# Ranking tokens per expert: high and low parts of the weights in one table of 40 rows

## The edit

The high and the low part of the turned weights stand in one table of 40 rows: the high part in rows 0 to 7, the low part in rows 32 to 39, and zeros between. The one-hot tables hold their 8 columns twice, at 0 and at 32, before they are turned. One matmul of a pick then sums over both parts. The tables are cleared by five fills in place of four subtractions. The row of weights is written twice, which takes one more linked step on VectorE.

```diff
+        TWIN = 32
+        SEEN = TWIN + E
+        hot = g.sh1_raw[:, 1, :].rearrange("p (t k c) -> p t k c", k=2, c=2 * TWIN)
+        ownT = g.spare[:, 0, :]
         hotT = g.spare[:, 2:4, :]
...
+        own2 = junk[0][:, 0:TT * 2 * TWIN].rearrange("p (t c) -> p t c", c=2 * TWIN)
...
                     for n in range(2):
                         cols = slice(n * 512, (n + 1) * 512)
-                        one = hotT[:, k, t * P:(t + 1) * P]
-                        pe.matmul(pR[u % 2][:, cols], one, ownT[0][:, cols], start=True, stop=False)
-                        mm = pe.matmul(pR[u % 2][:, cols], one, ownT[1][:, cols], start=False, stop=True)
+                        mm = pe.matmul(pR[u % 2][:, cols], hotT[:, k, t * P:(t + 1) * P], ownT[:, cols], start=True, stop=True)
...
-                    mm = pe.transpose(pR[0][0:E, t * P:(t + 1) * P], own2[:, t, :], g.ident[:, :])
+                    mm = pe.transpose(pR[0][0:SEEN, t * P:(t + 1) * P], own2[:, t, 0:SEEN], g.ident[:, :])
...
-                        mm = pe.transpose(pR[1][0:E, t * P:(t + 1) * P], hot[:, t, k, :], g.ident[:, :])
+                        mm = pe.transpose(pR[1][0:SEEN, t * P:(t + 1) * P], hot[:, t, k, 0:SEEN], g.ident[:, :])
...
-                act.wait_ge(s["blank_ok"], 4)
-                act.activation(ownT[0][0:E, :], pR[0][0:E, :], ACT.Copy).then_inc(s["ownTh_ok"], 1)
+                act.wait_ge(s["blank_ok"], 5)
+                act.activation(ownT[0:SEEN, :], pR[0][0:SEEN, :], ACT.Copy).then_inc(s["ownTh_ok"], 1)
...
-                some = g.ident[:, :].unsqueeze(1).broadcast_to([P, TT, P])
-                for table in (ownT[0][:, :], ownT[1][:, :], hotT[:, 0, :], hotT[:, 1, :]):
-                    dve.tensor_tensor(table.rearrange("p (t c) -> p t c", c=P), some, some,
-                                      ALU.subtract).then_inc(s["blank_ok"], 1)
+                for table in (g.sh1_raw[:, 1, :], junk[0][:, 0:TT * 2 * TWIN], ownT.bitcast(F32),
+                              hotT[:, 0, :].bitcast(F32), hotT[:, 1, :].bitcast(F32)):
+                    dve.memset(table, 0.0).then_inc(s["blank_ok"], 1)
                 dve.wait_ge(s["neg_ok"], 1)
...
+                dve.wait_ge(s["blank_ok"], 5)
                 for k in range(2):
-                    ins = dve.tensor_tensor(hot[:, :, k, :], iota_f[:, :].unsqueeze(1).broadcast_to([P, TT, E]),
-                                            wide(eidx[:, :, k], E), ALU.is_equal)
+                    ins = dve.tensor_tensor(twin(hot[:, :, k, :]), both(iota_f[:, :].unsqueeze(1).broadcast_to([P, TT, E])),
+                                            eidx[:, :, k].unsqueeze(2).unsqueeze(3).broadcast_to([P, TT, 2, E]), ALU.is_equal)
                 link(ins)
...
-                dve.scalar_tensor_tensor(out=own2[:, :, :], in0=any_[:, :, :], scalar=-1.0, in1=own[:, :, :],
-                                         op0=ALU.add, op1=ALU.add).then_inc(s["own_ok"], 1)
+                link(dve.tensor_scalar(any_[:, :, :], any_[:, :, :], -1.0, None, ALU.add))
+                dve.tensor_tensor(twin(own2[:, :, :]), both(any_[:, :, :]), both(own[:, :, :]),
+                                  ALU.add).then_inc(s["own_ok"], 1)
                 dve.wait_ge(s["ownTh_ok"], 1)
-                dve.tensor_tensor(ownT[1][0:E, :], pR[0][0:E, :], ownT[0][0:E, :].bitcast(F32),
+                dve.tensor_tensor(ownT[TWIN:SEEN, :], pR[0][TWIN:SEEN, :], ownT[TWIN:SEEN, :].bitcast(F32),
                                   ALU.subtract).then_inc(s["ownTl_ok"], 1)
```

More of the change, by code:

```diff
@@ L1296, in stage_ffn @@
         eidx, w2 = m.sb("eidx", [P, TT, 2]), m.sb("w2", [P, TT, 2])
-        hot, hotw = m.sb("hot", [P, TT, 2, E]), m.sb("hotw", [P, TT, 2, E])
-        any_, own, own2 = m.sb("any", [P, TT, E]), m.sb("own", [P, TT, E]), m.sb("own2", [P, TT, E])
-        ownT = (g.spare[:, 0, :], g.spare[:, 1, :])
+        hotw = m.sb("hotw", [P, TT, 2, E])
+        any_, own = m.sb("any", [P, TT, E]), m.sb("own", [P, TT, E])
+        TWIN = 32
+        SEEN = TWIN + E
+        hot = g.sh1_raw[:, 1, :].rearrange("p (t k c) -> p t k c", k=2, c=2 * TWIN)
+        ownT = g.spare[:, 0, :]
         hotT = g.spare[:, 2:4, :]
@@ L1628, in _ @@
                 act.wait_ge(s["own_turned"], 1)
-                act.wait_ge(s["blank_ok"], 4)
-                act.activation(ownT[0][0:E, :], pR[0][0:E, :], ACT.Copy).then_inc(s["ownTh_ok"], 1)
+                act.wait_ge(s["blank_ok"], 5)
+                act.activation(ownT[0:SEEN, :], pR[0][0:SEEN, :], ACT.Copy).then_inc(s["ownTh_ok"], 1)
                 for k in range(2):
                     act.wait_ge(s["hot_turned"], k + 1)
-                    act.activation(hotT[0:E, k, :], pR[1][0:E, :], ACT.Copy).then_inc(s["hotT_ok"], 1)
+                    act.activation(hotT[0:SEEN, k, :], pR[1][0:SEEN, :], ACT.Copy).then_inc(s["hotT_ok"], 1)
                 def high_of_w1(i, e):
@@ L1698, in wide, with twin, both @@
                     return a.unsqueeze(2).broadcast_to([P, TT, n])
+                def twin(a):
+                    return a.rearrange("p t (d c) -> p t d c", c=TWIN)[:, :, :, 0:E]
+                def both(a):
+                    return a.unsqueeze(2).broadcast_to([P, TT, 2, E])
                 dve.wait_ge(s["iota_ok"], 1)
                 link(dve.tensor_copy(iota_f[:, :], iota_i[:, :]))
-                some = g.ident[:, :].unsqueeze(1).broadcast_to([P, TT, P])
-                for table in (ownT[0][:, :], ownT[1][:, :], hotT[:, 0, :], hotT[:, 1, :]):
-                    dve.tensor_tensor(table.rearrange("p (t c) -> p t c", c=P), some, some,
-                                      ALU.subtract).then_inc(s["blank_ok"], 1)
+                for table in (g.sh1_raw[:, 1, :], junk[0][:, 0:TT * 2 * TWIN], ownT.bitcast(F32),
+                              hotT[:, 0, :].bitcast(F32), hotT[:, 1, :].bitcast(F32)):
+                    dve.memset(table, 0.0).then_inc(s["blank_ok"], 1)
                 dve.wait_ge(s["neg_ok"], 1)
@@ L1734, in _ @@
                 dve.tensor_copy(g.n3[:, :, D + 2:D + 4], w2[:, :, :]).then_inc(s["pay_ok"], 1)
+                dve.wait_ge(s["blank_ok"], 5)
                 for k in range(2):
-                    ins = dve.tensor_tensor(hot[:, :, k, :], iota_f[:, :].unsqueeze(1).broadcast_to([P, TT, E]),
-                                            wide(eidx[:, :, k], E), ALU.is_equal)
+                    ins = dve.tensor_tensor(twin(hot[:, :, k, :]), both(iota_f[:, :].unsqueeze(1).broadcast_to([P, TT, E])),
+                                            eidx[:, :, k].unsqueeze(2).unsqueeze(3).broadcast_to([P, TT, 2, E]), ALU.is_equal)
                 link(ins)
                 for k in range(2):
-                    ins = dve.tensor_tensor(hotw[:, :, k, :], hot[:, :, k, :], wide(w2[:, :, k], E), ALU.mult)
+                    ins = dve.tensor_tensor(hotw[:, :, k, :], hot[:, :, k, 0:E], wide(w2[:, :, k], E), ALU.mult)
                 link(ins)
-                link(dve.tensor_tensor(any_[:, :, :], hot[:, :, 0, :], hot[:, :, 1, :], ALU.add))
+                link(dve.tensor_tensor(any_[:, :, :], hot[:, :, 0, 0:E], hot[:, :, 1, 0:E], ALU.add))
                 link(dve.tensor_tensor(own[:, :, :], hotw[:, :, 0, :], hotw[:, :, 1, :], ALU.add))
-                dve.scalar_tensor_tensor(out=own2[:, :, :], in0=any_[:, :, :], scalar=-1.0, in1=own[:, :, :],
-                                         op0=ALU.add, op1=ALU.add).then_inc(s["own_ok"], 1)
+                link(dve.tensor_scalar(any_[:, :, :], any_[:, :, :], -1.0, None, ALU.add))
+                dve.tensor_tensor(twin(own2[:, :, :]), both(any_[:, :, :]), both(own[:, :, :]),
+                                  ALU.add).then_inc(s["own_ok"], 1)
                 dve.wait_ge(s["ownTh_ok"], 1)
-                dve.tensor_tensor(ownT[1][0:E, :], pR[0][0:E, :], ownT[0][0:E, :].bitcast(F32),
+                dve.tensor_tensor(ownT[TWIN:SEEN, :], pR[0][TWIN:SEEN, :], ownT[TWIN:SEEN, :].bitcast(F32),
                                   ALU.subtract).then_inc(s["ownTl_ok"], 1)
```

## What the kernel has to compute

```python
s = jax.nn.sigmoid(z) + expert_bias
logits = jnp.log(jnp.clip(s, 1e-12)) * SCALING
probs = jax.nn.softmax(logits, axis=-1)
topk_w, topk_idx = jax.lax.top_k(probs, K)                 # K = 2
topk_w = topk_w / jnp.clip(topk_w.sum(-1, keepdims=True), 1e-12)
pair_e, pair_w = topk_idx.reshape(-1), topk_w.reshape(-1)
assigned = pair_e[None, :] == jnp.arange(E)[:, None]       # E = 8
wmat = jnp.where(assigned, pair_w[None, :], -jnp.inf)
kept_w, kept_pair = jax.lax.top_k(wmat, cap)
xe = xf[pair_tok[kept_pair]]
h = jax.nn.gelu(jnp.einsum('ecd,ehd->ech', xe, fc1_w) + fc1_b[:, None, :], approximate=False)
oe = jnp.einsum('ech,edh->ecd', h, fc2_w) + fc2_b[:, None, :]
y = jnp.zeros((N, Cx), x.dtype).at[kept_tok.reshape(-1)].add((oe * kept_w[..., None]).reshape(-1, Cx))
sh = jax.nn.gelu(xf @ sh1_w.T + sh1_b, approximate=False) @ sh2_w.T + sh2_b
```

## Where the time went without the edit

| | |
|---|---|
| median of 3 runs | 644.66 us |
| profiled execution | 645.76 us, span 644.0 us |
| TensorE matmuls busy | 601.5 us (93%) |
| TensorE weight loads busy | 500.0 us (78%) |
| VectorE busy | 369.5 us (57%) |
| ScalarE busy | 380.5 us (59%) |
| GpSimd busy | 311.7 us (48%) |
| pick matmuls (two lines, 64 of them) | 25.2 us, about 0.39 us each |
| three kinds of passes of the ranks on VectorE | 13.0, 10.5 and 5.5 us |
| mean granted TensorE clock | 0.969 of full speed |

### Its profile

One profiled execution on the slowest core, in us unless ns is written; L12 is line 12 of the kernel. 1 busy time (PEld: TensorE's weight loads), 2 busy tenths in 40 slices (PEclk: granted clock), 3 DMA queues, 4 the chain that ended last, 5 costly groups with the idle time before them and its releaser, 6 DMA issues. The chain is left out here.

```text
span 644.0 us, 11036 instructions
## 1 busy us (share of the span) xinstructions
PE 601.5 (93%) x3866; PEld 500.0 (78%) x3866; DVE 369.5 (57%) x1117; ACT 380.5 (59%) x756; POOL 311.7 (48%) x216
## 2 busy tenths in 40 slices
PE   7999999999999999989999999999645999999984
PEld 6889999998999899866666666678523798898974
DVE  3455554563565457317676776763448687276871
ACT  4667666664777464328888888863334507366640
POOL 4878657966696564100000110100673474258994
PEclk9999999999999999999999999999858999999996
DMA  7947774676542500010111111602031032358623
GB/s 259 396 160 195 202 183 145 169 186 174 166 152 91 164 0 18 17 55 25 39 58 59 58 58 51 226 2 92 41 119 78 0 108 91 128 140 210 172 34 41
DMA packets 35316, 73.45 MB, mean 114 GB/s; under 512 B 4128, under 2 KB 13728, under 8 KB 34752
## 3 DMA queue, kind: packets, MB, share of 16 engines
q1 hardware_dynamic: 31552, 68.03, 34.1%
q0 software_dynamic: 3712, 4.75, 4.3%
HBM read 58.73 MB, written 14.03 MB: 113 GB/s over the span
## 5 line engine op out<-in xcount | busy, mean ns | idle before, releaser
L632 POOL TENSOR_TENSOR front_cNl<-front_rawN,front_cNh 128x1024 fp32r<-128x1024 f32 x32 | 76.5, 2394 | 33.3 <-ACT front_cNh L477 33.3
L624 POOL TENSOR_TENSOR front_cTl<-front_rawT,front_cTh 128x1024 fp32r<-128x1024 f32 x31 | 73.9, 2390 | 32.0 <-ACT front_cTh L468 32.0
L1078 ACT ACTIVATE all_lent<-all_lent,heads_negmax 128x256 f32<-128x256 f32 x128 | 63.5, 498 | 24.5 <-DVE heads_negmax L1213 24.5
L81 PE MATMUL front_pO<-front_cNh,front_pth 128*128 128x256 f32 x256 | 77.4, 302 | 0.0
L493 ACT ACTIVATE front_pth<-front_ring 128x512 fp32r<-128x512 f32 x64 | 38.1, 596 | 63.5 <-PE front_ring L285 63.1
L1213 DVE CUSTOM_DVE_ANT_0 all_lent<-heads_pS,heads_bias 128x256 f32<-128x256 f32 x128 | 46.6, 420 | 49.7 <-PE heads_pS L984 49.7
L83 PE MATMUL front_pO<-front_cNh,front_ptl 128*128 128x256 f32 x256 | 72.4, 283 | 0.0
L82 PE MATMUL front_pO<-front_cNl,front_pth 128*128 128x256 f32 x256 | 72.3, 282 | 0.0
L729 DVE TENSOR_TENSOR front_ptl<-front_ring,front_pth 128x512 fp32r<-128x512 f32 x64 | 43.9, 686 | 38.1 <-ACT front_pth L493 38.1
L1469 POOL DMA_INDIRECT out<-ffn_junk,exp_index x24 | 44.5, 1855 | 29.6 <-DVE ffn_junk L1845 24.3
L81 PE MATMUL front_pS<-front_cTh,front_qh 128*128 128x512 f32 x126 | 50.6, 402 | 1.5 <-DVE front_cTl L829 1.5
(11 more groups left out here) (274 smaller groups left out, 1706.4 us busy)
## 6 DMA issues: line engine op xcount, KB each, us to landing
front_rawT<-ctxT SPq DMA_DIRECT2D x32, 512.0 KB, 6.0
front_rawN<-ctxN SPq DMA_DIRECT2D x32, 512.0 KB, 4.3
bias_table<-front_table SPq DMA_DIRECT2D x8, 512.0 KB, 6.8
all_room<-fc SPq DMA_DIRECT2D x8, 512.0 KB, 4.0
all_small<-fc SPq DMA_DIRECT2D x8, 512.0 KB, 3.8
heads_bias<-bias_table SPq DMA_DIRECT2D x8, 384.0 KB, 3.4
places<-heads_zeros SPq DMA_DIRECT2D x8, 325.0 KB, 6.0
all_room<-places SPq DMA_DIRECT2D x8, 260.0 KB, 3.3
```

The source lines that it names most:

```text
L81: pe.matmul(out, lhs[0], rhs[0], start=start, stop=False)
L624: pool.tensor_tensor(lo, rawT[:, h % RING, :, :], hi.bitcast(F32), ALU.subtract).then_inc(s["cTl_ok"] if st else first_l[half], 1)
L632: pool.tensor_tensor(lo, rawN[:, h % RING, :, :], hi.bitcast(F32), ALU.subtract).then_inc(s["cNl_ok"], 1)
L1078: act.activation(prob[u % 2][:, a, :], prob[u % 2][:, a, :], ACT.Exp, bias=negmax[:, u % 2, a:a + 1], scale=-1.0, accum_out=sums[:, u % 2, ...
```

## Timing with the edit

Faster: a run takes 1.2% less time than it did.

The kernel after takes 636.67 us (median of 4 runs, 635.08 to 640.0) against 644.68 us before (median of 4, 642.93 to 647.95). The ratio is 0.9882, with a 95% interval of 0.9836 to 0.9928, so the change saves 8.0 us, by the interval between 4.6 and 10.6 us (644.68 x 0.0072 and x 0.0164). The profiled execution of the kernel after took 640.0 us, the slowest of its four, with a span of 638.2 us. So its trace shows 5.8 us of difference, not 8.0. Beside the experiments the kernel before ran 19 more times, with a median of 643.86 us; against that the change saves 7.2 us.

What follows compares the result with a forecast made beforehand. VectorE's serial chain was taken to bound the kernel up to the first pick, TensorE the picking stretch, with VectorE limiting its rounds afterwards. Savings 3.3 + 2.0 - 0.4 = 4.9 us gave 639.8 us, range 636.0 to 643.5.

Steps and rivals of the forecast that it cites:

- The likeliest case: Whole kernel: time within 1% of the kernel before, chance 0.64; faster by over 1% had 0.32, slower 0.04.
- TensorE's rounds turn into VectorE's rounds: Picking stretch: a 4.67 us round loses four matmuls, TensorE needs 3.75 us, VectorE 3.97 us and becomes the limit.
- The term for the ranks: Picking stretch: halved picks save 3.3 us, 2.6 us in four rounds and perhaps 0.7 us in ranks ahead and behind.
- The 0.7 us for the ranks ahead and behind: Ranks before and after the four rounds: perhaps 0.7 us saved by the halved picks.
- The clearing term: Head of the stage: five fills replacing four two-operand passes start the routing chain sooner, taken as 2.0 us.
- two cases: Clearing: chain starts 1 us sooner if fills stand behind GpSimd's addition, the whole 2.5 us if not.
- Doubled one-hots and the extra linked step: Routing chain: doubled one-hots, 40-row table and one more linked step add about 0.4 us, an estimate.
- What follows moves along: After the picks: scattered rows, fetched rows and experts hang on the two chains and move along with them.
- The way to about 646 us: Rival: doubled writes and fills wait for GpSimd, picks' gain ends as TensorE waiting; about 646 us, no separate chance given.

## Looking back

### Why the prediction was right, and which sizes were off

The forecast was 639.8 us (636.0 to 643.5), a gain of 4.9 us; 636.67 us was measured. The range held it, but near its lower edge: the gain was 1.6 times the forecast one, and that the time still lies inside is owed to the width of the range as much as to the sum. The likeliest case was put within 1%; the measured ratio of 0.9882 lies just outside that. The sum was 3.3 us for the ranks, 2.0 us for the clearing and 0.4 us lost to new work; the two traces show 5.24, 1.63 and 0.37 us, 6.5 us in all.

**The main cause of the gain is the halving of the pick matmuls.** A pick (TensorE) lays out the weights that a rank (VectorE's counting passes) counts; there are 16 of each. With the picks' matmuls put back to four and all else of the change kept, the kernel took 643.02 us against 636.67 us, the round of a shared tile and two picks went from 3.83 back to 4.67 us, and the 16 ranks from 29.66 back to 34.14 us. From the first pick to the first expert's rows it took 45.79 to 45.80 us in all three traces with four matmuls in a pick, and 40.54 to 40.56 us in all three with two, whatever else was changed: 5.24 us. Clearing by fills was worth 2.4 us alone in the kernel before (641.47 us against 643.86 us). In the changed kernel the difference between old and new clearing couldn't be resolved (637.76 us against 636.67 us).

**TensorE's rounds turn into VectorE's rounds: right.** The prediction said that a round (a shared tile and two picks, 4.67 us) would lose 0.92 us of matmuls, but that VectorE would become the limit at 3.97 us. In the kernel after, VectorE was busy 4.93 to 4.97 us of every 5, and leaving out another 0.93 us of TensorE work in each round left the round at 3.83 us and the time at 637.51 us.

**The term for the ranks was mis-sized: 3.3 us forecast, 4.48 us measured.** This is the step that missed. The four rounds themselves gave 2.8 us, where 2.6 was said, but the agreement is partly luck. The forecast took 0.65 us for each of four rounds, where its own figures give 4.67 - 3.97 = 0.70 us. And only the two middle rounds lasted 4.67 us before; they gained 0.84 us each, while the first and the last went from 4.35 to 3.82 and 3.75 us. The 0.7 us for the ranks ahead and behind was a guess; it is 0.85 ahead (first rank pass to the first addition, 9.66 to 8.81 us) and 0.81 behind (6.44 to 5.63 us). In those stretches too VectorE had idled, 0.2 to 0.3 us ahead of four of their eight ranks, waiting for a pick. The busy share put VectorE's round at 3.97 us; packed tightly it is 3.83. What fits is that records of successive passes overlap: the addition is recorded with 0.41 us after, but the next pass starts 0.33 us behind its start. Where VectorE idles between passes, nothing would hide that end, and its busy share overstates the round that it can reach; this was argued from the records and not tested by a run of its own.

**The pick ahead of the first rank wasn't counted.** The first rank pass waits for the first pick, which lost two matmuls of 0.23 us. From the pick's start to the rank pass it is 1.24 us before and 0.78 us after, 0.46 us less. Nor was the way behind the ranks, from the last places to the first expert's rows: 10.41 to 10.42 us in the three traces with four matmuls in a pick, 10.12 to 10.14 us in the three with two, 0.30 us less. Together the removed matmuls are worth 0.46 + 4.48 + 0.30 = 5.24 us of trace time. Of the 7.4 us of matmuls the rest, 2.1 us, became waiting: in the kernel after, TensorE's weight loads for the picks wait 2.7 us for VectorE's ranks, and before there was no such wait.

**The clearing term was 2.0 us for a chain that starts sooner; 1.63 us in the trace.** The 2.0 us lay between two cases: 1 us if fills stand behind GpSimd's addition as an old pass did, 2.5 us if not. The second holds. An old pass did stand behind GpSimd's addition: it lasted 5.61 us before, beside a median of 1.27, and 4.49 us where subtractions were put back. The fills didn't: 0.91 us each in every trace, five of them done at 483.0 us. This agrees with the Trainium skill, "SBUF — State Buffer", section "Who interferes with whom", by which a VectorE instruction with two SBUF inputs contends with a GpSimd one that reads SBUF, and one with at most one input outside the two-port modes doesn't. (An operation on 8 elements by a constant, with one input, did last 1.27 instead of 0.17 us beside GpSimd; whether it ran in such a mode no run shows.) The full 2.5 us didn't come because the sigmoid input itself was 0.84 us later, counted from the stage's start (7.77 against 6.93 us). In the trace after, all twelve gate matmuls, from which the sigmoid's input comes, were 0.43 us apart, until 483.0 us; before, the last ones were 0.23 us apart. The granted clock in the slice from 480 to 485 us was 0.68 after and 0.94 before: of the two levels, 1.2 and 2.4 GHz, the upper came later after TensorE's wait ahead of the stage. What TensorE does there is the same in both kernels, so this is scatter. In the four traces with fills throughout the chain began after 7.11, 7.40, 7.59 and 7.80 us, on average 1.95 us sooner than the 9.43 us before, so the trace after is at the unlucky end.

**Doubled one-hots and the extra linked step: right, 0.37 us against 0.4 forecast.** This is the whole chain's length, 10.43 to 10.80 us, and it includes what GpSimd held up in either. That was nearly the same: beside their usual lengths four operations lost 2.6 us before and three lost 2.6 us after. The 40 rows cost TensorE nothing that shows: eight transpositions took 1.40, 1.61, 1.89 and 1.90 us with 40 rows in four traces, 1.38 and 1.87 us with 8 rows in two.

**What follows moves along: right.** From the first expert's rows to the end it was 94.09 and 94.42 us.

The stretches of the stage add to 6.9 us in the two traces. Of these, 0.4 us lie between TensorE's first transposition of the weights and the first pick (7.32 and 6.92 us) and aren't due to the picks; with only the fills changed it was 6.91 us, and the slice from 495 to 500 us had a granted clock of 0.50 before and 0.66 to 0.81 in all five other traces. The medians differ by 8.0 us, with an interval from 4.6 to 10.6. What lies between is within the scatter of the runs and has no cause that a trace shows.

**The way to about 646 us fell.** It had the fills and the doubled writes wait for GpSimd, and the picks' gain end as TensorE waiting. No fill waited for GpSimd, the doubled writes cost tenths of a microsecond, and of the picks' 7.4 us only 2.1 us ended as waiting.

### What to carry to other kernels

Where a product is summed over high and low parts and the contraction is short (8 rows here), both parts can stand under each other in one table, and the second matmul is saved. Here this costs TensorE nothing: the matmuls of a pick ran over all 128 rows before too (128*128 in their records), with zeros where nothing stood, and take 0.23 us each in both kernels. Such a saving is worth only what it takes to reach the next engine's pace, so before counting matmuls, sum the other engine's work in one round: here 7.4 us came off TensorE and 5.2 us off the stage, and after that less TensorE work gave nothing. Small steps of a serial VectorE chain beside GpSimd's tensor operations should be read one by one, as an 8-element operation can last as long as GpSimd's whole pass.

### What the runs showed of the hardware that wasn't expected

- An operation of 8 elements per partition on VectorE (an addition of two SBUF operands, and one by a constant) lasted 1.22 and 1.27 us beside GpSimd's passes of 128x512 elements, about 1.28 us each (5.11 us for four), and 0.17 us without them.
- GpSimd's addition of 128x2048 elements lasted 5.55 us beside VectorE's subtractions from the outset and 4.57 to 4.59 us in the traces where VectorE began with fills, one of which went on to subtractions. Its operation just before (`ffn_earlier`, 128x128) lasted 1.19 us there and 0.29 us in the five others. So the holding up seems to go both ways; no run changed only this.
- VectorE's fill of 128x1024 float elements is recorded with 0.91 us, but fills start 1.07 us apart; the subtraction of two such operands lasted 1.21 us where nothing held it up. The saving of fills lies in their not being held up more than in their own length.
